# Rotary embedding: the halves of q and k exchanged by ScalarE out of PSUM, and one sine product from SBUF in place of two half-partition ones

## The diff under test

For each rotated unit ScalarE copies the lower half of the PSUM bank to the upper half of the second TT buffer and the upper to the lower (two copies of 64 partitions, "turn"). VectorE waits for both copies, multiplies PSUM by the cosine, and later, just ahead of the sum, multiplies the exchanged copy by the sine in place, with all 128 partitions at once. The bank is released after this sine product. In the plan the copies stand at 0.1 us after the unit's end, the cosine product moves from 0.1 to 1.4 us, the sum stays at 2.2 us and the square at 3.2 us. Two semaphores are added and an unused one removed.

```diff
--- before.py
+++ after.py
...
@@ -286,7 +286,8 @@
         u = (H, tile, b)
         if u in ROPE:
             k = ROPE[u]
-            pl(self.vec, t + 0.1, "rope1", k)
+            pl(self.act, t + 0.1, "turn", k)
+            pl(self.vec, t + 1.4, "rope1", k)
             pl(self.vec, t + 2.2, "rope2", k)
             pl(self.act, t + 3.2, "sq", k)
             pl(self.pool, t + 4.0, "qsum", k)
@@ -897,7 +898,7 @@
             elif kind == "sneg":
                 self.vector_trig(ve, *a)
             elif kind == "rope1":
-                self.vector_rope_products(ve, *a)
+                self.vector_rope_cos(ve, *a)
             elif kind == "rope2":
                 self.vector_rope_sum(ve, *a)
             elif kind == "vev":
@@ -975,16 +976,13 @@
             ve.wait_ge(s["csm"], 64)
             ve.tensor_mul(self.WROW[:, :], self.CS16[:, 0:1], self.CS16[:, 1:2]).then_inc(s["wrow"], 1)
 
-    def vector_rope_products(self, ve, k):
+    def vector_rope_cos(self, ve, k):
         s = self.s
         H, t, b = ROPE_UNITS[k]
         u = USEQ[H, t, b]
         ps = self.pbank(u)
-        cs = self.trig(H)
-        cos = cs[:, b * 512:(b + 1) * 512]
-        sin = cs[:, 1024 + b * 512:1024 + (b + 1) * 512]
-        t1, t2 = self.TT[:, 0, :], self.TT[:, 1, :]
-        ve.wait_ge(s["ud"], u + 1)
+        cos = self.trig(H)[:, b * 512:(b + 1) * 512]
+        ve.wait_ge(s["tu"], k + 1)
         if k >= 1:
             ve.wait_ge(s["qk"], k)
         if t == 0 and b == 0:
@@ -992,9 +990,7 @@
             if H == 1:
                 ve.wait_ge(s["out0"], 16 * 32)
                 ve.wait_ge(s["out1"], 16 * 32)
-        ve.tensor_mul(t1, ps, cos)
-        ve.tensor_mul(t2[0:64, :], ps[64:128, :], sin[0:64, :])
-        ve.tensor_mul(t2[64:128, :], ps[0:64, :], sin[64:128, :]).then_inc(s["pf"], 1)
+        ve.tensor_mul(self.TT[:, 0, :], ps, cos).then_inc(s["rc"], 1)
 
     def vector_rope_sum(self, ve, k):
         s = self.s
@@ -1013,8 +1009,11 @@
             dst = self.qhead(H, h)[:, b * 512:(b + 1) * 512]
             if b == 0 and h >= 4:
                 ve.wait_ge(s["sc"], STEP_END[64 * H + 2 * (h - 4) + 1])
+        t2 = self.TT[:, 1, :]
+        ve.wait_ge(s["rc"], k + 1)
+        ve.tensor_mul(t2, t2, self.trig(H)[:, 1024 + b * 512:1024 + (b + 1) * 512]).then_inc(s["pf"], 1)
         ve.wait_ge(s["pf"], USEQ[H, t, b] + 1)
-        ve.tensor_add(dst, self.TT[:, 0, :], self.TT[:, 1, :]).then_inc(s["qk"], 1)
+        ve.tensor_add(dst, self.TT[:, 0, :], t2).then_inc(s["qk"], 1)
 
     def vector_v(self, ve, v):
         s = self.s
@@ -1218,6 +1217,8 @@
                 self.scalar_ln_norm(ac, *a)
             elif kind == "lcopy":
                 self.scalar_ln_copy(ac, *a)
+            elif kind == "turn":
+                self.scalar_turn(ac, *a)
             elif kind == "sq":
                 self.scalar_square(ac, *a)
             elif kind == "hk":
@@ -1276,6 +1277,19 @@
         ac.wait_ge(s["lt"], 2 * i + part + 1)
         ac.copy(dst, src).then_inc(s["lc"], 1)
 
+    def scalar_turn(self, ac, k):
+
+        s = self.s
+        H, t, b = ROPE_UNITS[k]
+        ps, t2 = self.pbank(USEQ[H, t, b]), self.TT[:, 1, :]
+        ac.wait_ge(s["ud"], USEQ[H, t, b] + 1)
+        if k >= 1:
+            ac.wait_ge(s["qk"], k)
+        if H == 1 and t == 0 and b == 0:
+            ac.wait_ge(s["out1"], 16 * 32)
+        ac.copy(t2[0:64, :], ps[64:128, :])
+        ac.copy(t2[64:128, :], ps[0:64, :]).then_inc(s["tu"], 1)
+
     def scalar_square(self, ac, k):
         s = self.s
         H, t, b = ROPE_UNITS[k]
```

## What the kernel has to compute

```python
q = (x @ Wq).reshape(b, s, N_HEADS, HEAD_DIM).transpose(0, 2, 1, 3)
k = (x @ Wk).reshape(b, s, N_KV, HEAD_DIM).transpose(0, 2, 1, 3)
...
x1, x2 = (x[..., :hd // 2], x[..., hd // 2:])
rotated = jnp.concatenate([-x2, x1], axis=-1)
return x * c + rotated * si
...
scores = jnp.einsum('bhqd,bhkd->bhqk', q, k) / jnp.sqrt(jnp.float32(HEAD_DIM))
weights = jax.nn.softmax(scores, axis=-1)      # causal
ctx = jnp.einsum('bhqk,bhkd->bhqd', weights, v)
```

## The kernel as it stood

| what | value |
|---|---|
| time, median of 3 runs | 3914.86 us (3914.63 to 3914.94) |
| profiled execution, its time | 3915.32 us |
| its span, slowest core | 3913.8 us (8 cores: 3906.4 to 3913.8) |
| TensorE busy | 3801.8 us, 97% |
| VectorE busy | 2368.3 us, 61% |
| ScalarE busy | 1293.8 us, 33% |
| granted TensorE clock, mean of a core | 0.995 to 0.997 |

### Its profile

The page is one execution under the profiler, slowest core; times in us unless marked ns, Lnnn a source line. Parts: engine busy times, 40 slices in busy tenths (PEclk is TensorE's granted clock), DMA queues, the critical chain, the costliest instruction groups (busy, mean ns, idle before and its releaser), DMA issues.

```text
span 3913.8 us, 58965 instructions; the slowest of 8 cores (3906.4 to 3913.8 us)
## 1 busy us (share of the span) xinstructions
PE 3801.8 (97%) x18424; PEld 1770.8 (45%) x18424; DVE 2368.3 (61%) x3859; ACT 1293.8 (33%) x1921; POOL 302.3 (8%) x458
## 2 busy tenths in 40 slices
PE   4999999999999999999999999999989999999999
PEld 2444444444444444444444444444434444444444
DVE  6576667774223388888488888888885223322232
ACT  4344444443111120110166665666663111100000
POOL 0111111110000000000001010101000000000000
PEclk9999999999999999999999999999999999999999
DMA  7333333334666677776523232322224666656664
GB/s 216 71 71 71 63 68 71 71 71 95 152 153 153 141 171 175 184 182 164 100 44 60 49 60 44 60 49 54 50 44 103 151 151 151 142 130 145 152 147 120
DMA packets 124093, 425.47 MB, mean 109 GB/s; under 512 B 14080, under 2 KB 22416, under 8 KB 92560
## 3 DMA queue, kind: packets, MB, share of 16 engines
q0 software_dynamic: 42336, 243.39, 35.2%
q1 hardware_dynamic: 81456, 178.33, 13.1%
HBM read 593.72 MB, written 71.30 MB: 170 GB/s over the span
## 4 chain that ended last, share of the span: by engine, by line
PE 86%; DVE 8%; issue 3%; ACT 2%; DMA 1%; DVEq 0%; POOL 0%; ACTq 0%; SPq 0%; POOLq 0%
PE PS L744 73%; PE PS L812 5%; PE PS L793 5%; DVE BST L940 1%; DVE ACC L1097 1%; DVE ER L1164 1%; ACT ER L1341 1%; DMA RB<-x_tm 1%; PE PS L751 1%; PE PS L750 1%; PE PS L820 1%; DVE TT L996 1%; DVE TT L997 1%; PE PS L854 0%; DVE ACC L1099 0%
## 5 line engine op out<-in xcount | busy, mean ns | idle before, releaser
L744 PE MATMUL PS<-RB,WS 128*128 128x512 bf16 x7296 | 1723.7, 379 | 0.3 <-DVE TT L1121 0.3
L744 PE MATMUL PS<-RA,WS 128*128 128x512 bf16 x7296 | 1680.0, 380 | 7.7 <-ACT RA L1277 4.3
L744 PEld LDWEIGHTS PS<-RA,WS 128*128 128x128 bf16 x7296 | 712.9, 98 | 835.5 <-issue 21.1
L744 PEld LDWEIGHTS PS<-RB,WS 128*128 128x128 bf16 x7296 | 710.4, 98 | 826.6 <-issue 3.2
L1341 ACT ACTIVATE ER<-PS,NEGB 128x1024 bf16<-128x1024 f32 (+2 forms) x640 | 623.3, 983 | 371.0 <-PE PS L793 353.2
L1121 DVE TENSOR_TENSOR TT<-PS,KV 128x512 f32<-128x512 f32 x128 | 88.5, 692 | 500.5 <-PE PS L744 500.4
L812 PE MATMUL PS<-ER,KV 128*128 128x512 bf16 (+3 forms) x1280 | 340.4, 348 | 18.7 <-ACT ER L1341 11.1
L793 PE MATMUL PS<-X,KV 128*128 128x512 bf16 (+3 forms) x1280 | 340.4, 348 | 10.9 <-ACT ER L1341 10.9
L676 POOL DMA_DIRECT2D WS<-wt x228 | 124.2, 545 | 2377.9 <-PE PS L744 1419.3
L1097 DVE TENSOR_TENSOR ACC<-ACC,ER 128x512 f32<-128x512 f32 x384 | 265.5, 691 | 66.4 <-ACT ER L1341 50.2
L1195 DVE SCALAR_TENSOR_TENSOR OC<-X,STAB,PS 128x512 f32<-128x512 f32 x128 | 95.1, 743 | 330.5 <-PE PS L751 321.6
(11 more groups left out here) (93 smaller groups left out, 2216.6 us busy)
## 6 DMA issues: line engine op xcount, KB each, us to landing
WS<-wt POOLq DMA_DIRECT2D x228, 1024.0 KB, 9.8
KV<-x_b SPq DMA_DIRECT2D x128, 256.0 KB, 5.4
xprime<-TT SPq DMA_DIRECT2D x128, 256.0 KB, 5.3
RC<-xprime SPq DMA_DIRECT2D x128, 256.0 KB, 7.5
out_b<-TT SPq DMA_DIRECT2D x128, 256.0 KB, 6.9
RB<-x_tm SPq DMA_DIRECT2D x8, 2048.0 KB, 26.4
KV<-x_tm SPq DMA_DIRECT2D x8, 2048.0 KB, 13.5
ER<-bft POOLq DMA_DIRECT2D x64, 64.0 KB, 10.6
```

Of the source, the lines that this page charges most:

```text
L744: mm = pe.matmul(out, self.WS[:, w % 3, kc, :], self.col(src, kc, b), start=(kc == 0), stop=(kc == NKC - 1 and t < FFN))
```

## Expected

TensorE, busy for 97% of the span, was taken to bound the kernel. About 8 us of new exponential waits plus about 2 us for the longer way, less some 5 us, gave about +5 us: 3920 us, range 3907 to 3938.

## Measured

About level: a run takes 0.17% more time than it did.

The changed kernel takes 3921.34 us (median), the kernel before 3915.57 us in the same comparison. The ratio is 1.0017 with a 95% interval of 1.0010 to 1.0024: slower by some 6 us (5.8 us between the medians, 6.7 us by the ratio), just inside 0.2%. Some executions of every kernel are several per cent longer at a lower granted clock; the medians here are over all executions, the ratios over the others. Forecast were 3920 us.

A forecast was written before the change was run, and what follows sets the result against it.

The forecast's parts named there:

- The direction of the sum: Whole kernel: the terms sum to about +5 us; chances faster by over 0.2% 0.17, within 0.2% 0.43, slower 0.40.
- That can give back some 5 us: Second half's attention stage: VectorE, less late, answers ScalarE sooner, which idles 79 us ahead of the bound; some 5 us back.
- way to the other side: TensorE's 22 us of waits for exponentials: mostly VectorE's lateness, its relief takes away half, giving about 3904 us.
- About 8 us: Second half: copies queue ahead of exponentials on ScalarE; one in seven of 80 units meets one more TensorE wait, about 8 us.
- 0.5 us each, about 2 us: Last units of each half: the longer way to the rotated result lengthens TensorE's waits for the sum of squares, about 2 us.

## Review

### Why the prediction was right in its time and wrong in its terms

The time came out as forecast: 3920 us were predicted with a range of 3907 to 3938, and 3921.34 were measured, slower by 0.17% (0.10 to 0.24). The direction of the sum was right, and the stage that pays was right as well: the second half's attention stage took 1095.3 us in place of 1089.3, and nothing else got longer to speak of. Matmul by matmul the net effects are of the forecast's size too: in that stage 25 value products start 11.3 us later in all (some 8 us of new waits were forecast), 10 sums of squares 3.1 us later (2 us), and 21 matmuls, most of them value products, give 11.0 us back (5 us). But what each part of the change costs by itself was far off, and that the parts cancel so nearly is luck.

**The main cause.** The change does two things of about 30 us each. VectorE loses one product of 0.69 us per rotated unit, which by itself makes the kernel 32 us faster: with one full sine product straight from PSUM, no copies and no exchange of halves, the kernel took 3882.56 us against 3914.85. And the rotated result, which now has to go through ScalarE first, comes later, which with ScalarE's load takes the 32 us back and 6 more. That the hand-over, not ScalarE's load, makes most of this was shown twice. With the relief and with copies of the full length on ScalarE for which nobody waits, the kernel took 3887.07 us: 4.5 us for the load, and from there to the changed kernel 34.3 us with nearly the same work on both engines. And with copies cut to 8 columns the changed kernel took 3893.81 us, but 3913.98 us once VectorE's cosine product also had to wait for a small GpSimd operation, so that the rotated result came 0.62 us later with nothing added on ScalarE or VectorE. The mean time from a unit's last matmul to ScalarE's square of the rotated result, 3.97 us with the relief alone, 5.07 before and 5.34 after the change, orders all eight kernels measured as the length of the second half's attention stage does.

**"That can give back some 5 us": the relief was mis-sized.** It is worth 32 us. VectorE was 86% busy in the second half's attention stage, and in the kernel before it stood idle for TensorE ahead of only 11 of 66 cosine products between 2000 and 2900 us: it was late nearly always, and ScalarE's queue waited for it at the square and at the bound. The prediction read the idle time of ScalarE ahead of the bound (79 us) and took only a small part of it for a gain. The forecast's way to the other side, that VectorE's lateness makes most of the exponentials' waits and its relief takes half of them away, was the right reading of VectorE and too small: the relief alone took the value products' waits for exponentials from 10.9 to 0.8 us between 2000 and 2900 us.

**"About 8 us" for the copies ahead of exponentials: the size depends on what else is late, and it was not the main cost.** The same copies added to the kernel before, with nothing waiting for them, cost nothing that can be measured (3915.41 against 3914.85 us, ratio 0.9994 to 1.0026, and the stage at 1089.1 against 1089.3 us): they filled time in which ScalarE stood idle anyway. With the relief in place they cost 1.7 us of the stage. Where the result is late already they cost more: from the short copies that are held back to the changed kernel, with the square at 5.29 and 5.34 us, the stage grew by 4.5 us and the time by 7.4 us (3913.98 to 3921.34). VectorE also stood longer ahead of its cosine product there (29.1 in place of 20.7 us between 2000 and 2900 us), so 7.4 us is the most that the copies' length can have cost, and 8 us was not far off for it. The new waits at exponentials do come, 32 in place of 18 at the value products of one core between 2000 and 2900 us, but with the same load and no hand-over there were 4: the wait of the two engines for each other makes them, with the copies on top.

**"0.5 us each, about 2 us" for the longer way: the place was wrong, and so the size.** The prediction saw the longer way only behind the last units of a half, where TensorE waits for the sum of squares; those waits didn't grow (10.1 us before, 8.4 after). Ten other sums of squares, in the midst of the stage, start later, by 3.1 us in all. But most of the longer way's price is paid at the value products: it acts all through the second half's stage, through the queues of ScalarE and VectorE, which are worked in order, and an exponential behind a square waits for the square's operand. The price was there to be measured: with the three products of before only moved 1.3 us later in VectorE's list the kernel took 3930.99 us, 16 us more, without any work added.

VectorE's queue is FIFO and so is ScalarE's: the Trainium skill says so in "PSUM — Partial Sum Buffer", section "Engine vs sequencer instructions", and the trace agrees, with ScalarE 1.46 us idle at a square. The Trainium skill's "Perfetto Trace Analysis", section "Optimizing Scalar/DVE Operations", has it that with a saturated VectorE handing some work to ScalarE may make sense. The trace agrees only in part: with VectorE 86% busy the work handed over was worth 32 us on VectorE, and handing it over cost 38.

**What stays open.** Holding the cosine product back delays both the rotated result and all that stands behind that product in VectorE's queue. VectorE's idle time ahead of its cosine products between 2000 and 2900 us was 5.8 us with the short copies, 20.7 us with the cosine product held back and 29.1 us in the changed kernel, so VectorE's standing still could explain much of what the hold-back cost (16.3 us of the stage) without the later square. Moving the products later without any hand-over was dear as well, with 0.6 us of such idle time, so the queue's order alone is enough; but how the hand-over's 34 us split between VectorE's idle time, the later place of the products in its list and the later square wasn't measured apart. Nor was a cosine product ahead of the copies tried.

### What to carry to other kernels

Where two engines work fixed lists in order and wait for each other, price an operation that moves between them by when its result comes and not by the time it takes: here 1.23 us per unit of copies that nobody waits for cost 0 to 4.5 us in all, and a hand-over by which the result came 0.62 us later cost 20. Before moving work, measure the two halves apart, the receiver's load with nobody waiting for it and the giver's relief with the work simply left out; two runs would have shown that 32 us hang on VectorE's product, so that any way of handing the exchange over has 32 us to spend. An operation that is split over partitions is the first thing to look for: half the partitions cost as much as all of them.

### What the runs showed of the hardware that had not been expected

- ScalarE's copies of 64 partitions by 512 out of PSUM took 582 and 577 ns, its copy of 128 partitions 579 ns; cut to 8 columns they took 162 and 157 ns. As on VectorE (693 and 684 ns for 64 partitions, 690 for 128) the columns count and the partitions don't. The Trainium skill's "VectorE: DVE Perf Modes", section "⚠️ The TRN2 errata — SBUF-src ops pay a fixed extra latency per instruction", gives (N+151)/0.96 ns for an fp32 sum of two tensors, with 691 ns for 512 columns; the rows agree (690 ns for the fp32 sum of exponentials).
- VectorE's product took the same from PSUM (689 ns) as from SBUF (690 ns), while ScalarE's copy took longer from SBUF with bf16 output (617 ns) than from PSUM with fp32 output (577 to 582 ns).
- A hand-over that brought the rotated result 0.62 us later, 80 times in a half, cost about 16 us of the second half's stage and some 2 us in the first half's (862.6 to 865.0 us), where VectorE has more room (in the kernel before 492 us busy of the 700 from 200 to 900 us, 70%, in place of 86%).
